# Attention's out projection evacuated by ScalarE and added on GpSimd, and half a block of the next group's FFN layer 1 moved ahead of the first layer 2

**Trace summary.** One profiled execution on the slowest core, in us unless ns is written; L12 is line 12 of the kernel. 1 busy time (PEld: TensorE's weight loads), 2 busy tenths in 40 slices (PEclk: granted clock), 3 DMA queues, 4 the chain that ended last, 5 costly groups with the idle time before them and its releaser, 6 DMA issues.

```text
span 353.1 us, 8612 instructions
## 1 busy us (share of the span) xinstructions
PE 320.1 (91%) x2873; PEld 191.9 (54%) x2873; DVE 273.1 (77%) x458; ACT 221.9 (63%) x434; POOL 184.6 (52%) x296
## 2 busy tenths in 40 slices
PE   2855799999999999999999999999979999999995
PEld 2731344454545444445455454445558888888883
DVE  3879889989889998998999999874364676677452
ACT  3350477878778778787787778867424555454442
POOL 4677476775775865967989967511201133023100
PEclk9985699999999999999999999999989999999999
DMA  6964054423424424424324233000000000000000
GB/s 182 301 139 110 23 172 100 117 58 96 115 56 103 105 51 111 104 51 114 97 59 116 70 81 86 8 9 2 0 3 30 0 30 30 30 0 30 30 31 30
DMA packets 39676, 25.43 MB, mean 72 GB/s; under 512 B 4048, under 2 KB 39264, under 8 KB 39520
## 3 DMA queue, kind: packets, MB, share of 16 engines
q1 hardware_dynamic: 39200, 24.80, 27.1%
q10 hardware_dynamic: 448, 0.27, 0.4%
HBM read 5.12 MB, written 2.11 MB: 20 GB/s over the span
## 4 chain that ended last, share of the span: by engine, by line
PE 81%; ACT 7%; DVE 5%; DMA 3%; issue 2%; POOL 0%; ACTq 0%; SPq 0%; DVEq 0%
PE OT L1142 18%; PE S L1108 14%; PE S L1261 9%; PE S L1262 8%; PE P L1070 4%; PE S L1096 3%; PE P L1175 3%; PE P L1159 3%; DVE NMAX L819 3%; ACT OTS L620 3%; PE P L1271 2%; PE P L1083 2%; PE P L1272 2%; ACT HT L588 2%; PE S L1251 2%
## 5 line engine op out<-in xcount | busy, mean ns | idle before, releaser
L819 DVE TENSOR_REDUCE NMAX<-S 128x4 f32<-128x1024 f32 x128 | 154.0, 1218 | 17.6 <-PE S L1096 16.2
L615 ACT ACTIVATE PT<-S 128x512 f32<-128x512 f32 x256 | 139.0, 598 | 23.0 <-PE S L1108 21.2
L1096 PE MATMUL S<-ST 64*128 64x256 bf16 x512 | 84.2, 284 | 7.1 <-DVE NMAX L819 6.4
L1108 PE MATMUL S<-ST 64*128 64x256 bf16 x512 | 84.6, 275 | 4.1 <-ACT PT L615 2.0
L1142 PE MATMUL OT<-PT,VS 128*32 128x256 f32 x1024 | 68.5, 385 | 0.2 <-ACT PT L615 0.2
L918 DVE SCALAR_TENSOR_TENSOR LO<-S,HI 128x512 fp32r<-128x512 f32 x64 | 41.8, 687 | 34.7 <-ACT HI L671 33.8
L1108 PEld LDWEIGHTS S<-ST 64*128 64x128 bf16 x512 | 33.0, 94 | 45.8 <-ACT PT L615 30.5
L671 ACT ACTIVATE HI<-S 128x512 fp32r<-128x512 f32 x56 | 30.7, 604 | 34.4 <-PE S L1262 32.5
L1261 PE MATMUL S<-HI,W 128*128 128x512 f32 x128 | 52.1, 407 | 0.0
L1262 PE MATMUL S<-LO,W 128*128 128x512 f32 x128 | 50.7, 396 | 0.0
L494 POOL TENSOR_TENSOR FHLO<-FH,FHHI 128x512 fp32r<-128x512 f32 x8 | 10.3, 1288 | 67.6 <-DVE FHHI L905 67.6
(11 more groups left out here) (128 smaller groups left out, 456.4 us busy)
## 6 DMA issues: line engine op xcount, KB each, us to landing
ST<-QKP SPq DMA_DIRECT2D x94, 128.0 KB, 2.5
SWAPPED<-TURNED SPq DMA_DIRECT2D x52, 64.0 KB, 2.0
out<-OUT SPq DMA_DIRECT2D x8, 256.0 KB, 2.1
X<-in_x SPq DMA_DIRECT2D x1, 1024.0 KB, 8.4
ST<-MROW SPq DMA_DIRECT2D x16, 64.0 KB, 2.0
GA<-gate_rows SPq DMA_DIRECT2D x1, 1024.0 KB, 4.9
ST<-NOROW SPq DMA_DIRECT2D x12, 64.0 KB, 2.1
ROPE<-in_rope SPq DMA_DIRECT2D x1, 512.0 KB, 5.3
```

The lines of the kernel that those rows point to most:

```text
L615: act.activation(PT[:, h % (2 * QUAD), :, :], S2[h % 2][:, :, :], ACT.Exp).then_inc(exp_ready, 1)
L819: dve.tensor_reduce(NMAX[:, b.pair, :, :, j].rearrange("p t a -> p a t"), S1[j % 2][:, :, :, :], AX.X, ALU.max, negate=True).then_inc(max_ ...
L1096: ins = pe.matmul(S1[j % 2][:, a, t, :], rows[:, 0, t * LANES:(t + 1) * LANES], rows[:, 1, :], start=True, stop=True)
L1108: ins = pe.matmul(S2[h % 2][:, t, :], rows[:, 1, t * LANES:(t + 1) * LANES], rows[:, 0, :], start=True, stop=True)
```

**Starting point.**

| what | value |
|---|---|
| median of 3 runs | 357.64 us (356.87 to 358.28) |
| profiled execution | 354.95 us, span of its core 353.1 us |
| busy share of the span | TensorE 91%, VectorE 77%, ScalarE 63%, GpSimd 52% |
| chain that ended last | TensorE 81%, ScalarE 7%, VectorE 5%, DMA 3% |
| addition to X on VectorE (L835) | 16 times, median 415 ns, from 63.3 to 261.6 us |
| granted TensorE clock, 40 slices | above 0.9 in every slice from 44 us on but one, at 256.0 to 264.8 us, where it is between 0.8 and 0.9 |

**Task.**

```python
h = _layernorm(x) * (1 + ca) + sa                # per sequence, from silu(c) @ wmod
x = x + ga * attention(h, w_q, w_k, w_v, w_o)    # RoPE, softmax, 16 heads of 8
h = _layernorm(x) * (1 + cb) + sb
h = concatenate([h, -h])                         # 256 wide
h = 2 * relu(s0 * (h @ K0))                      # K0, K1, K2: True -> 1.0, False -> -1.0
h = 2 * relu(s1 * (h @ K1))                      # 512 -> 512
x = x + gb * (s2 * (h @ K2))                     # 512 -> 128
```

**Patch.** ScalarE copies the out projection from P to a new SBUF tile ATT at step 6, after the exponentials of that step. GpSimd adds ATT to X at the end of its iteration. Whoever waited for the addition in order to write P now waits for the copy. At the end, TensorE runs the first two of the four contraction steps of block 0 of the second group's layer 1 between the last out projection and the first group's layer 2; that group's pass is taken out of TensorE's loop. ScalarE makes the last copy between the second and the third of its four HI blocks, and GpSimd makes the last addition ahead of the loop that finishes the FFN's norm (f_norm).

```diff
@@ -35,8 +35,8 @@
 
 
 PE_AT = dict(qk=0, values=(3, 5, 7), last_values=1, turn_y=2, turn_y_back=3, v=4, turn_max=5, out=6, turn_x=7, gates=3)
-ACT_AT = dict(copy_ot=1, copy_yt=3, copy_v=4, copy_mt=5, modulate=7)
-DVE_AT = dict(turn=0, statistics=5, y=2, add=6)
+ACT_AT = dict(copy_ot=1, copy_yt=3, copy_v=4, copy_mt=5, copy_o=6, modulate=7)
+DVE_AT = dict(turn=0, statistics=5, y=2)
 
 LAST = BATCHES - 1
 SIGNS, WIDE, NARROW = 9, 10, 11
@@ -147,6 +147,7 @@
         RDEN = sb("RDEN", [LANES, TILES, HEADS])
         YN = sb("YN", [LANES, TILES, EMB])
         YT = sb("YT", [EMB, SEQ])
+        ATT = sb("ATT", [LANES, TILES, EMB])
         GROWS = sb("GROWS", [BATCHES, EMB])
         GA = sb("GA", [LANES, BATCHES, EMB])
         WOG = sb("WOG", [EMB, EMB])
@@ -448,6 +450,11 @@
                 wait(pool, o_ready, b.count(1, 0))
                 ga = GA[:, b.known, :] if b.known is not None else GA[:, bass.ds(b.number(), 1), :].rearrange("p o e -> p (o e)")
                 pool.tensor_tensor(WOG[:, :], WO[:, :], ga, ALU.mult).then_inc(wog_ready, 1)
+
+            def add_attention(b):
+                wait(pool, o_copied, b.count(1, 1))
+                xs = X[:, b.known, :, :] if b.known is not None else X[:, bass.ds(b.number(), 1), :, :].rearrange("p o t e -> p (o t) e")
+                pool.tensor_tensor(xs, ATT[:, :, :], xs, ALU.add).then_inc(x1_ready, 1)
 
             def iteration(b):
                 tail, following, prep, ahead = b.plus(-1), b.plus(1), b.plus(3), b.plus(4)
@@ -476,6 +483,8 @@
                     h_low(1)
                 if prep.exists():
                     rotate_and_split(prep)
+                if tail.exists():
+                    add_attention(tail)
 
             def f_norm(g):
                 pool.wait_ge(f_stats, g + 1)
@@ -566,6 +575,7 @@
             for b in range(9, BATCHES):
                 iteration(Batch(0, b))
             gate_weights(Batch(0, LAST))
+            add_attention(Batch(0, LAST))
             with pool.Fori(2, GROUPS) as g:
                 f_norm(g)
                 h_low(g)
@@ -623,6 +633,11 @@
                 wait(act, yT_ready, b.count(1, 1))
                 wait(act, o_ready, b.count(1, 0))
                 act.activation(YT[:, :], P[:, 0:SEQ], ACT.Copy).then_inc(yT_copied, 1)
+
+            def copy_o(b):
+                wait(act, o_ready, b.count(1, 1))
+                wait(act, x1_ready, b.count(1, 0))
+                act.activation(ATT[:, :, :].rearrange("p t e -> p (t e)"), P[:, 0:SEQ], ACT.Copy).then_inc(o_copied, 1)
 
             def copy_mt(b):
                 wait(act, mT_ready, b.count(1, 1))
@@ -641,6 +656,8 @@
                             copy_ot(tail)
                         if s == ACT_AT["copy_yt"]:
                             copy_yt(tail)
+                        if s == ACT_AT["copy_o"]:
+                            copy_o(tail)
                     elif s == ACT_AT["copy_yt"]:
                         copy_gates()
                     if prep.exists() and s == ACT_AT["copy_v"]:
@@ -735,8 +752,10 @@
             copy_ot(last)
             f_relu(1, 0, 0)
             copy_yt(last)
-            for kb in range(1, BLOCKS):
-                f_relu(1, 0, kb)
+            f_relu(1, 0, 1)
+            copy_o(last)
+            f_relu(1, 0, 2)
+            f_relu(1, 0, 3)
             f_gate(0)
             with act.Fori(1, GROUPS - 1) as g:
                 f_group(g, True)
@@ -828,12 +847,6 @@
                 dve.tensor_tensor(YN[:, :, :].rearrange("p t (h d) -> p (t h) d", d=HEAD_DIM), y[:, :, 0:HEAD_DIM],
                                   RDEN[:, :, :].rearrange("p t h -> p (t h)").unsqueeze(2).to_broadcast(
                                       [LANES, TILES * HEADS, HEAD_DIM]), ALU.mult).then_inc(y_normed, 1)
-
-            def add_attention(b):
-                wait(dve, o_ready, b.count(1, 1))
-                xs = X[:, at(b), :, :] if b.known is not None else X[:, at(b), :, :].rearrange("p o t e -> p (o t) e")
-                dve.tensor_tensor(xs, P[:, 0:SEQ].rearrange("p (t e) -> p t e", t=TILES), xs,
-                                  ALU.add).then_inc(x1_ready, 1)
 
             def iteration(b):
                 tail, prep, ahead = b.plus(-1), b.plus(3), b.plus(5)
@@ -850,8 +863,6 @@
                     if tail.exists():
                         if s == DVE_AT["y"]:
                             normalise_y(tail)
-                        if s == DVE_AT["add"]:
-                            add_attention(tail)
                     if ahead.exists() and s == DVE_AT["statistics"] + 1:
                         aggregate(ahead)
                     if b.known == 0 and s == 1:
@@ -1022,7 +1033,6 @@
             low(1, 0, 1)
             low(1, 0, 2)
             low(1, 0, 3)
-            add_attention(last)
             dve.wait_ge(x1_ready, BATCHES)
             with dve.Fori(1, GROUPS - 2) as g:
                 f_group(g, 2)
@@ -1049,7 +1059,7 @@
                 elif b.known == PROLOGUE + 1:
                     pe.wait_ge(mT_copied, 2)
                 else:
-                    wait(pe, x1_ready, b.count(1, -4))
+                    wait(pe, o_copied, b.count(1, -4))
                 for t in range(TILES):
                     ins = pe.transpose(P[:, t * LANES:(t + 1) * LANES], XH[:, t, :], EYE[:, :])
                 ins.then_inc(xT_ready, 1)
@@ -1150,7 +1160,7 @@
                 if b.plus(4).exists():
                     wait(pe, turned_k, b.count(1, 5))
                 else:
-                    wait(pe, x1_ready, b.count(1, 0))
+                    wait(pe, o_copied, b.count(1, 0))
                 if b.known == TURN_AT[1][0] - 1:
                     pe.wait_ge(f_hT, 2)
                 for t in range(TILES):
@@ -1219,7 +1229,7 @@
                         pe.wait_ge(yT_copied, LAST - 2)
                         f_turn(0)
                     if (b.known, s) == TURN_AT[1]:
-                        pe.wait_ge(x1_ready, LAST - 1)
+                        pe.wait_ge(o_copied, LAST - 1)
                         f_turn(1)
                     if b.known == LAST - 1 and s >= LAYER0_STEP:
                         f = s - LAYER0_STEP
@@ -1252,7 +1262,7 @@
                     pe.matmul(layer_bank(g, 0, f), w, FHLO[:, :], start=False, stop=True).then_inc(block_ready, 1)
 
             def f_layer1(g, f, blocks=range(BLOCKS)):
-                if f == 0 and not (isinstance(g, int) and g == 0):
+                if f == 0 and blocks[0] == 0 and not (isinstance(g, int) and g == 0):
                     pe.wait_ge(lo_ready, g * 8 + 2)
                 for kb in blocks:
                     if f == 0:
@@ -1281,8 +1291,8 @@
                                        FY[:, t // 2, (t % 2) * LANES:(t % 2 + 1) * LANES], EYE[:, :])
                 ins.then_inc(y_back, 1)
 
-            def f_group(g, more):
-                f_layer1(g, 0)
+            def f_group(g, more, begun=0):
+                f_layer1(g, 0, range(begun, BLOCKS))
                 if more:
                     f_turn(g + 1)
                 f_turn_back(g - 1)
@@ -1345,9 +1355,11 @@
             turn_y_back(last)
             f_layer0(1, (3,))
             project_out(last)
-            pe.wait_ge(x1_ready, BATCHES)
+            f_layer1(1, 0, range(0, 2))
+            pe.wait_ge(o_copied, BATCHES)
             f_layer2(0)
-            with pe.Fori(1, GROUPS - 1) as g:
+            f_group(1, True, 2)
+            with pe.Fori(2, GROUPS - 1) as g:
                 f_group(g, True)
             f_group(GROUPS - 1, False)
             f_turn_back(GROUPS - 1)
```

More of the change, by code:

```diff
@@ L210, in adaln_block @@
         y_turned, rden_ready, y_normed = sem("y_turned"), sem("rden_ready"), sem("y_normed")
-        yT_ready, yT_copied, o_ready, x1_ready = sem("yT_ready"), sem("yT_copied"), sem("o_ready"), sem("x1_ready")
+        yT_ready, yT_copied, o_ready, o_copied, x1_ready = (sem("yT_ready"), sem("yT_copied"), sem("o_ready"), sem("o_copied"),
+                                                             sem("x1_ready"))
         gates_turned, grows_copied, wog_ready = sem("gates_turned"), sem("grows_copied"), sem("wog_ready")
```

**After the run.** Change in run time: -0.44%.

| what | before | after |
|---|---|---|
| median of 20 runs | 355.91 us | 354.85 us |
| ratio to before | | 0.9956, 95% interval 0.9934 to 0.9977 |
| profiled execution, span | 354.95 us, 353.1 us | 353.63 us, 351.8 us |

The ratio stands for 0.0044 x 355.91 = 1.6 us less (0.8 to 2.4); it isn't the quotient of the two medians, which differ by 1.06 us. One of the changed kernel's 20 runs took 715.0 us and counts as slow, so the ratio leaves it out; nothing on record shows why. A second set, in which the same changed kernel ran 12 times and the kernel before 23 times, gave 354.23 against 356.15 us, ratio 0.9936 (0.9911 to 0.9961), 2.3 us less.

A forecast was written before the change was run, and what follows sets the result against it. TensorE was taken to set the pace before and after. About 1.55 us from the end of attention and 1.5 us from the clock, summed as 3 us less 0.2 for a later transpose, gave 354.8 us, range 353.0 to 356.9.

The forecast's parts named there:

- its sum: At the end of attention: the gains there and from the clock, 3 us, less 0.2 for a later transpose.
- The likeliest outcome: Whole kernel: faster by over 0.5%, chance 0.70, against 0.21 for within 0.5% and 0.09 for slower.
- The clock's part: Behind TensorE's idle stretch at the end of attention: with 0.4 us idle the clock holds, another 1.5 us gained.
- The other part: End of attention: layer 2 starts 0.65 us earlier with 0.92 us of later work done, about 1.55 us.
- a later transpose: Third group: GpSimd's norm comes behind the last addition, so its transpose may wait some tenths; 0.2 us taken off.
- The terms of the prediction: End of attention: second LO block at about 260.4, then four matmuls at 0.23 us, issue ending at about 261.4.
- the fifteen copies and additions inside the iterations: Inside attention: the fifteen copies, 0.38 us each on ScalarE, should neither cost nor bring anything.
- the room: Inside attention: ScalarE sits idle ahead of modulating HT, 8.1 us in 11 times, 0.74 us each.
- the rival by which the copies delay the exponentials: Inside attention: no slack, 15 x 0.38 = 5.7 us lost against 1.55 gained, giving 361.8 us; slower had chance 0.09.

**Why the prediction held in time and range, and where it did not.**

The prediction was 354.8 us, and 354.85 us was measured, a small gain as forecast. The agreement flatters it: its sum, 2.8 us, was taken from a median of 357.64 us of 3 runs, and 20 runs of the kernel before have a median of 355.91, which lies inside the predicted range too. Against that the gain was 1.6 us (0.8 to 2.4) in one set and 2.3 us (1.4 to 3.2) in another. The likeliest outcome, a gain of over 0.5%, was given 0.70; the first set has 0.44% and the second 0.64%, and both intervals hold 0.5%, so this stays undecided.

The main cause of the gain is that TensorE no longer stands idle for 1.97 us behind the last out projection of attention, and that its clock no longer falls there. The stretch from the start of that projection to ScalarE's gating of the second FFN group, with the same work in it, took 18.54 us before and 15.76 us after, 2.78 us less.

- **The clock's part, predicted at 1.5 us, held.** Before, the granted clock was at 0.51, the lower of its two levels (1.2 GHz), for 3.37 us behind the idle stretch. When only that stretch was filled with seven matmuls whose product nobody reads, layer 2 started as late as before, the clock stayed at 1.00, and the stretch took 17.01 us: 1.53 us less. This agrees with the Trainium skill, "TensorE: Matmul & The Clock Gate", Part 1, which says that "the default state is throttled, and activity releases the throttle". That the size agrees so closely is in part luck: in a second trace of the kernel before the lower level lasted 5.70 us, and the stretch took 19.73 us.
- **The other part, predicted at 1.55 us less 0.2 for a later transpose, held as well**: 2.78 - 1.53 = 1.25 us. Layer 2 started 2.16 us behind the out projection in place of 2.65, a gain of 0.49 us where 0.65 was predicted, with the predicted 0.92 us of layer 1 done. (The terms of the prediction, 260.4 + 4 x 0.23, give 261.3 us and not its 261.4.) The transpose of the third group's norm did come a little late: it started 0.44 us behind the matmul ahead of it (266.06 - 265.62), whose pace is 0.23.
- **The prediction laid the gain to the moved half block; either half of the change would do.** With ScalarE's copy and GpSimd's addition alone, and the half block of layer 1 put back, the stretch took 15.82 us; with the half block moved alone, and the addition on VectorE, 16.08. They fill the same idle time, so the gains of 2.72 and 2.46 us don't add.
- **That the fifteen copies and additions inside the iterations cost nothing was the step that failed.** ScalarE did have the room, and the rival by which the copies delay the exponentials did not come about, as fourteen of the fifteen iterations of the first trace took as long as before. But the room was not where the prediction read it: ScalarE's wait ahead of HT, the modulated input, went only from 8.1 to 7.7 us, and the copy fits into a gap ahead of the next exponentials. Part of VectorE's relief became a longer wait for scores (11.0 to 13.6 us). And the prediction priced ScalarE alone. GpSimd's 0.73 us per iteration was hidden in all iterations but one: where GpSimd also expands the FFN's narrow weights (2.86 + 1.27 us), its split of the maxima came too late for TensorE's transpose, and the iteration took 13.56 us in place of 13.17 (13.59 and 13.74 in other traces of kernels with this addition). With the additions inside the iterations back on VectorE it took 13.17 again; that kernel's median, 353.51 us, is the lowest of all, but its ratio to the kernel before, 0.9937 (0.9913 to 0.9962), isn't set apart from the changed kernel's.
- **What was not in the sum at all is the start.** The profiled execution of the changed kernel lost 1.10 us ahead of the first copy or addition that the change moves. Two groups of projections ran at half the clock there (granted 0.53, against 1.00 before), which left it 0.84 us late at a group of score products (35.55 against 34.71 us), and a longer wait for a transfer (1.63 against 1.38 us) makes up the rest. A second trace had other matmuls slow, and the kernel before reached the same point at 54.97 us once and at 56.03 us once. This scatter, 1.06 us between two traces of one kernel, is of the size of the gain that was measured.
- **Why the timed gain is no larger stays open.** Behind the start, the first traces of both kernels differ by 2.78 - 0.39 = 2.4 us. Whether the change shifts the mean of the start as well was not settled. In a second trace of the changed kernel two iterations took 1.59 us longer in sum, because a transfer landed late, which one trace can't tell from chance.

That GpSimd adds from a tile in SBUF and not from PSUM follows the Trainium skill, "Trainium Kernel Development and Optimization", Key Constraints: GpSimd can't access PSUM. No run here tried it.

**What to carry to other kernels.**

An idle stretch of TensorE can have to be priced twice, by its length and by the slower matmuls behind it; here, with 1.97 us of idle time, the second was as large as all the rest of the gain (1.53 and 1.25 us), while the 0.33 to 0.47 us that were left in the changed kernels cost no clock. Two ways of filling the same stretch share one gain, so take the one that costs nothing elsewhere: moving the half block alone left every iteration as it was, at 16.08 us for the stretch against 15.76. Before work goes to an engine that is half idle on average, as GpSimd was (52% busy), look at the one stage in which it is full.

**What was not expected of the hardware.**

The same instructions of the start ran at either clock level from one execution to the next: four matmuls took 1.13 or 2.07 us, sixteen took 1.07 or 1.94 us. In the trace of the kernel with the loop's additions back on VectorE four projections were slow (2.08 us) after an idle time of only 0.66 us, in the first trace of the kernel before the same four were fast (1.13 us) after 0.65 us, so the gap just ahead of a matmul doesn't tell its clock. A comparison of a kernel with itself, 12 runs against 23, gave 0.9971 (0.9942 to 1.0): differences of 1 us of 355 are at the edge of what such a comparison can tell.
